# Decoder block on eight cores: other first loads, two-row biases, weight pieces one tile later, memory tokens in four loads

## Chip, cores and metric

The kernel runs on all 8 cores of one Trainium2 chip. The metric is device time in microseconds of the slowest core. Each core does the same program on its own 16 of the 128 sequences, with no exchange between cores.

## What is computed

`x` is 128 sequences of 128 tokens of width 256; `ctx` is a memory of the same shape.

```python
def attn(x):                      # 16 heads of width 16
    Q, K, V = heads(x @ Wq.T + bq), heads(x @ Wk.T + bk), heads(x @ Wv.T + bv)
    s = Q @ K.T / 4 + sigmoid(et_gate) * time_bias[clip(j - i)] + is_gate
    return merge(softmax(s) @ V) @ Wo.T + bo      # merged in (head, sequence, token) order
def xattn(x, mem):                # no biases on q, k, v
    return merge(softmax(heads(x @ Wq.T) @ heads(mem @ Wk.T).T / 4) @ heads(mem @ Wv.T)) @ Wout.T + bout
def ffn(x):                       # FP4 rounding in blocks of 16, of inputs, weights and h
    h = silu(q4(x) @ q4(w_gate).T) * (q4(x) @ q4(w_up).T)
    return q4(h) @ q4(w_down).T
x = layernorm(x + attn(x)); x = layernorm(x + xattn(x, ctx)); out = layernorm(x + ffn(x))
```

## The kernel before, in words

One tile is one sequence. The program is written out by hand for each engine, in order; semaphores tie the engines together. SyncE (SP) issues all DMAs, on one queue. Sums need more bits than one fp16 has, so an operand is kept as a high and a low fp16 part: ScalarE (ACT) writes the high part, VectorE (DVE) or GpSimd (POOL) the low part, and TensorE (PE) adds three products.

**First loads** (L227 to L243). `small` holds the identity, head parity, gates, the biases `bq_bk` (copied to all 128 partitions), `bv`, the time bias, `bo` and `bout`. SP issues its first 646 columns, then `Wq` and `Wk` together, four tiles of `xt`, the rest of `small`, `Wv` and `Wo`, four more tiles of `xt`, the FFN weights in three loads, the other tiles of `xt`, `wcross` and two tiles of `x`: 7.7 MB in all.

**Biases.** A bias enters a product as a matmul of `ones` with a 128-row fp16 tile in which one row holds the high part and another the low part. DVE makes `qk_bias` from all 128 rows of `bq_bk`, with `gates` columns 2 and 3 as row masks (L989 to L993), and `out_bias` for `bo` and `bout` in the same way (L1010 to L1014), the latter ahead of the first tile's maxima.

**Loop A, the self attention** (17 turns; turn i does tile i and the end of tile i-1). Per tile: PE writes the scores (`first_scores`), DVE reduces them to maxima (`maxima`, L970, two of 1.22 us), ACT writes the score banks anew with the bias (`seed`), PE turns the maxima (L337), adds the products (L323) and the shift (L330), ACT takes the exponentials (L611), PE projects v (L300) and, in the next turn, multiplies by v (L347). PE projects q and k of tile i+1 in between; ACT and DVE copy their two parts (L601, L606, L946, L951). SP stores the context of each tile (L254) after DVE wrote it (`ctxn_a`).

Beside it, loop A prepares later weights. The FFN weights come in 12 pieces of 384 columns. DVE rounds piece i to FP4 in turn i, 0 to 11 (L927 to L937, L1041), POOL undoes the magic constant and scales it (L840, L841), PE turns piece f = i - 3 (`fill`, L383), ACT and DVE copy it to `wgu` or `wdn` (L676, L1027). In turns 10 to 12 ACT writes the high part of three cross weights, and DVE the low part a turn later (L941).

**Memory tokens.** `mem_t` lies in the bytes of `wraw`, the raw FFN weights: tiles 4n to 4n+3 cover pieces up to 3, 6, 8 and 11. In SP's loop, at i = 12, four loads of 512 KB (L252) are issued together, once all 12 pieces are rounded. Their first use is ACT's copy of tile 0 (L642) in turn 13.

**Then** PE projects keys and values of the memory beside the end of loop A and the start of loop B, in which the cross attention, the FFN and three norms run as a five-stage pipeline over the tiles (20 steps). The change does not touch loop B.

At the start PE writes all score banks with 16 matmuls of `ones` (L405), after POOL has done all its memsets (`init_done`). ACT's first instruction is the tanh of the gate (L655), which brings a table load with it.

## Time and profile before

| | us |
|---|---|
| median of three runs | 496.62 (495.77 to 512.71) |
| profiled run | 494.8 |
| its span, the slowest core (core 7) | 493.3 |
| the other cores' spans | 487.4 to 493.0 |
| DVE busy | 382.7 (78%) |
| PE busy | 406.3 (82%) |
| ACT busy | 304.0 (62%) |
| POOL busy | 181.1 (37%) |

A span runs from a core's first instruction to its last; the profiled run's time is 1.5 us more than its longest span. Busy shares are averages over stages with different limits, so they say where to look and not what an edit is worth. "issue" in a row means that the engine waited for nothing that the profile shows. The column PEclk is the granted TensorE clock, 1.00 for 2.4 GHz and 0.50 for 1.2 GHz. Queue q1 carries the kernel's own DMAs, q8 and q14 carry instructions.

### The profile page before, as it was taken

What the parts mean: (1) busy time and instruction counts of PE and PEld (TensorE: products, weight loads), DVE (VectorE), ACT (ScalarE), POOL (GpSimd) and SP (SyncE); (2) the same over time, 40 slices, a digit from 0 to 9 for tenths busy, and PEclk for the clock granted to TensorE, in tenths of its full rate; (3) what the DMA queues carried; (4) which work ended last, traced back from release to release, by engine and by line L of the source; (5) the groups of instructions that cost most, each with busy time, mean ns of one, the idle gap of its engine ahead of it and who ended that gap; (6) DMA issues with size and microseconds to landing.
All of it is one profiled execution on the core that took longest, in us unless ns stands there. A gap on an engine that the chain in (4) does not pass through costs nothing.

```text
span 493.3 us, 17300 instructions; the slowest of 8 cores (487.4 to 493.3 us)
## 1 busy us (share of the span) xinstructions
PE 406.3 (82%) x5876; PEld 293.1 (59%) x5876; DVE 382.7 (78%) x972; ACT 304.0 (62%) x595; POOL 181.1 (37%) x303
## 2 busy tenths in 40 slices
PE   1599888888979876879988888898888889778884
PEld 1466666665757754656666665666556566555452
DVE  3789898989644343489989988998898899888772
ACT  2377878687966566555675576567557657654132
POOL 1023232323012332015446534644653563355321
PEclk9789999999989999799999999999999999998889
DMA  7932121211442210010011011011101100000000
GB/s 205 297 124 24 14 24 16 23 13 20 62 138 25 35 44 23 2 24 23 3 33 25 12 35 33 3 35 34 22 15 34 35 3 12 13 12 2 12 11 23
DMA packets 42325, 19.00 MB, mean 39 GB/s; under 512 B 34048, under 2 KB 40192, under 8 KB 42112
## 3 DMA queue, kind: packets, MB, share of 16 engines
q1 hardware_dynamic: 42240, 17.90, 15.9%
q8 instruction: 49, 0.80, 0.7%
q14 instruction: 36, 0.29, 0.2%
HBM read 13.70 MB, written 4.19 MB: 36 GB/s over the span
## 4 chain that ended last, share of the span: by engine, by line
DVE 34%; issue 23%; PE 23%; POOL 10%; ACT 5%; DMA 2%; DVEq 2%; POOLq 1%; ACTq 0%; SPq 0%
DVE mx L970 8%; POOL hq L879 4%; PE work L284 3%; PE scores L483 3%; DVE tg L1099 2%; POOL tg L870 2%; PE work L359 2%; PE work L398 2%; PE work L300 2%; DVE xn_c L1099 2%; DMA xt_a<-xt 2%; PE work L347 2%; DVE q L946 2%; PE work L492 1%; POOL rstd_f L849 1%
## 5 line engine op out<-in xcount | busy, mean ns | idle before, releaser
L970 DVE TENSOR_REDUCE mx<-scores 128x8 bf16<-128x1024 f32 x64 | 76.8, 1224 | 7.6 <-PE scores L313 7.6
L611 ACT ACTIVATE e<-scores 128x1024 f32<-128x1024 f32 x64 | 62.4, 1035 | 7.3 <-PE scores L330 7.1
L483 PE MATMUL scores<-wgu,xqt 128*128 128x352 f16 x384 | 66.2, 316 | 0.0
L870 POOL TENSOR_TENSOR tg<-tg,hm 128x352 f32<-128x352 f32 x30 | 31.4, 1046 | 78.0 <-DVE tg L1112 78.0
L483 PEld LDWEIGHTS scores<-wgu,xqt 128*128 128x128 f16 x384 | 36.8, 99 | 19.7 <-issue 0.4
L492 PE MATMUL work<-wdn,hqt 128*128 128x256 f16 x288 | 39.5, 289 | 7.6 <-ACT hqt L783 7.6
L783 ACT ACTIVATE hqt<-work 128x768 f16<-128x768 f16 x32 | 24.2, 808 | 32.0 <-PE work L359 32.0
L636 ACT ACTIVATE scores<-bias_kq 128x1024 f32<-128x1024 f32 x32 | 32.8, 1024 | 17.7 <-DVE mx L970 17.6
L601 ACT ACTIVATE q<-work,qk_scale 128x256 f16<-128x256 f32 x96 | 40.5, 482 | 3.3 <-PE work L284 2.7
L347 PE MATMUL work<-e,v 128*32 128x128 f32 x1024 | 37.1, 285 | 4.2 <-issue 2.8
L840 POOL TENSOR_TENSOR wnorm<-wnorm,wmagic 128x384 f32<-128x384 f32 x12 | 11.9, 996 | 72.8 <-DVE wnorm L1041 72.8
L492 PEld LDWEIGHTS work<-wdn,hqt 128*128 128x128 f16 x288 | 27.4, 102 | 16.9 <-issue 12.8
L720 ACT ACTIVATE hq<-hq 128x352 f16<-128x352 f32 x32 | 15.9, 497 | 32.1 <-POOL hq L872 28.1
L347 PEld LDWEIGHTS work<-e,v 128*32 128x32 f32 x1024 | 27.4, 113 | 9.6 <-issue 7.0
L284 PE MATMUL work<-xt_a,wself 128*128 128x128 f16 x384 | 32.3, 236 | 0.0
L732 ACT ACTIVATE xqt<-scores 128x256 f16<-128x256 f32 x32 | 12.5, 391 | 24.6 <-PE scores L366 18.9
L284 PEld LDWEIGHTS work<-xt_a,wself 128*128 128x128 f16 x384 | 27.6, 107 | 0.0
L879 POOL TENSOR_TENSOR hq<-hq 128x352 f16<-128x352 f32 x30 | 25.6, 852 | 2.2 <-ACT hq L720 1.7
L872 POOL TENSOR_TENSOR hq<-tg,hs 128x352 f32<-128x352 f32 x30 | 23.6, 785 | 6.3 <-POOL tg L870 6.0
L359 PE MATMUL work<-ident,hq 128*128 128x128 f16 x192 | 13.3, 218 | 14.2 <-POOL hq L879 14.2
L353 PE MATMUL work<-small_sb,ct 128*128 128x128 f32 x128 | 20.4, 283 | 3.1 <-ACT ct L751 3.0
L946 DVE SCALAR_TENSOR_TENSOR q<-work,qk_scale,q 128x256 f16<-128x256 f32 x32 | 13.9, 477 | 11.4 <-ACT k L606 11.4
(163 smaller groups left out, 1029.3 us busy)
## 6 DMA issues: line engine op xcount, KB each, us to landing
wraw<-w_ffn SPq DMA_DIRECT2D x3, 768.0 KB, 16.4
xt_a<-xt SPq DMA_DIRECT2D x4, 512.0 KB, 15.6
x_o<-x SPq DMA_DIRECT2D x16, 128.0 KB, 3.0
ctx_dram<-ctx SPq DMA_DIRECT2D x16, 128.0 KB, 3.4
wraw<-ctxt SPq DMA_DIRECT2D x4, 512.0 KB, 8.8
att<-ctx_dram SPq DMA_DIRECT2D x16, 128.0 KB, 3.3
out<-y_sb SPq DMA_DIRECT2D x16, 128.0 KB, 1.8
wself<-w_self SPq DMA_DIRECT2D x2, 512.0 KB, 8.6
```

Of the source, the lines that this page charges most:

```text
L284: ins = pe.matmul(to[:, cols], w[:, w_part, c // KC, kc, (c % KC) * P:(c % KC + 1) * P], src[:, x_part, kc, :], start=(not biased and kc = ...
L347: ins = pe.matmul(to[c0:c0 + ROWS, (h // 4) * P:(h // 4 + 1) * P], a.v[:, side, h, :], a.e[:, g, idx, :], start=True, stop=True)
L483: ins = pe.matmul(scores[:, 2 * half + kind, 0:HALF], xqt16[:, x_part, c, :], wgu[:, w_part, c, at:at + HALF], start=(x_part + w_part + c ...
L492: ins = pe.matmul(bank[0][:, 0:D], hqt16[:, h_part, c * P:(c + 1) * P], wdn[:, w_part, c, :], start=(n == 0 and c == 0), stop=(n == len(PA ...
L601: ins = act.activation(flat(a.q[:, side, part, m, :, :]), src[:, 0:KC * P], ACT.Copy, scale=qk_scale[:, m:m + 1])
L611: act.activation(t.e[:, 2 * pair:2 * pair + 2, :, :].rearrange("p g h n -> p (g h n)"), scores[:, 2 * pair:2 * pair + 2, :].rearrange("p g ...
L636: return act.activation(scores[:, 2 * pair:2 * pair + 2, :].rearrange("p g (h n) -> p (g h) n", n=P), table[:, :].unsqueeze(1).broadcast_t ...
L783: act.activation(hqt16[:, part, :], bank[part].bitcast(F16)[:, 0:IP], ACT.Copy)\
L870: link(pool.tensor_tensor(tg[:, half, :], tg[:, half, :], hm[:, half, :], ALU.subtract))
L879: pool.tensor_tensor(hq16[:, 1, to], hq[:, half, :], hq16[:, 0, to], ALU.subtract)\
L946: ins = dve.scalar_tensor_tensor(flat(a.q[:, side, 1, m, :, :]), src[:, 0:KC * P], qk_scale[:, m:m + 1], flat(a.q[:, side, 0, m, :, :]), A ...
L970: dve.tensor_reduce(at[:, 2 * pair:2 * pair + 2, :, 0], scores[:, 2 * pair:2 * pair + 2, :].rearrange("p g (h k) -> p g h k", k=P), AX_X, ...
```

## The change

The first loads become smaller and come in another order: identity, parity and gates alone (134 columns), `Wq`, one tile of `xt`, `Wk`, `bq_bk` for two partitions (0 and 32) only, the rest of `small`, three tiles of `xt`, then as before. The fourteen issues before the loop become eighteen. The biases are made on the two rows that are used, with the other rows set to zero by POOL once; `out_bias` is made in turn 13. PE starts when `ones` is set, runs 60 more matmuls of `ones` into a free bank, and projects q of tile 0 before the low part of `Wk` is there. ACT's table is loaded ahead of any data, by a tanh of a constant. Piece p is prepared in turn p + 1, and the memory tokens are loaded in four parts, after the stores of tiles 3, 6, 8 and 11.

```diff
+FIRST_PIECE = 1
+MEM_LOAD = {4: (0, 3), 7: (1, 6), 9: (2, 8), 12: (3, 11)}
+WARM = 60
...
@@ block.sync
-            first = SMALL["bq_bk"].stop
+            first, rest = SMALL["bq_bk"].start, SMALL["bq_bk"].stop
             sp.dma_start(small_sb[:, 0:first], small[:, 0:first]).then_inc(s["first_in"], 16)
-            sp.dma_start(wself[:, 0:2, :, :], w_self[:, 0:2]).then_inc(s["wqk_in"], 16)
-            sp.dma_start(xt_a[:, 0:XT_LOAD, :, :], xt[:, 0:XT_LOAD]).then_inc(s["xt_in0"], 16)
-            sp.dma_start(small_sb[:, first:SMALL_WIDTH], small[:, first:SMALL_WIDTH]).then_inc(s["small_in"], 16)
+            sp.dma_start(wself[:, 0, :, :], w_self[:, 0]).then_inc(s["wq_in"], 16)
+            sp.dma_start(xt_a[:, 0, :, :], xt[:, 0]).then_inc(s["xt_in_first"], 16)
+            sp.dma_start(wself[:, 1, :, :], w_self[:, 1]).then_inc(s["wk_in"], 16)
+            for row in (0, ROWS):
+                sp.dma_start(small_sb[row:row + 1, first:rest], small[row:row + 1, first:rest])\
+                  .then_inc(s["bqk_in"], 16)
+            sp.dma_start(small_sb[:, rest:SMALL_WIDTH], small[:, rest:SMALL_WIDTH]).then_inc(s["small_in"], 16)
+            sp.dma_start(xt_a[:, 1:XT_LOAD, :, :], xt[:, 1:XT_LOAD]).then_inc(s["xt_in0"], 16)
...
-                if i == PIECES:
-                    sp.wait_ge(s["wq_rounded"], PIECES)
-                    for n in range(TILES // XT_LOAD):
-                        tiles = slice(n * XT_LOAD, (n + 1) * XT_LOAD)
-                        sp.dma_start(mem_t[:, tiles, :], ctxt[:, tiles]).then_inc(s["mem_in" + str(n)], 16)
+                if i in MEM_LOAD:
+                    n, rounded = MEM_LOAD[i]
+                    sp.wait_ge(s["wq_rounded"], rounded)
+                    tiles = slice(n * XT_LOAD, (n + 1) * XT_LOAD)
+                    sp.dma_start(mem_t[:, tiles, :], ctxt[:, tiles]).then_inc(s["mem_in" + str(n)], 16)
@@ block.tensor
-            pe.wait_ge(s["init_done"], 1)
+            pe.wait_ge(s["ones_set"], 1)
...
-            pe.wait_ge(s["first_in"], 16)
+            for n in range(WARM):
+                pe.matmul(bank[3][:, 0:P], ones[:, :], ones[:, :], start=True, stop=True)
+            pe.wait_ge(s["bqk_done"], 1)
             pe.wait_ge(s["w_split"], 1)
-            project_qk_a(0, 0, 2 * KC).then_inc(s["qk_a"], 1)
+            project_qk_a(0, 0, KC)
+            pe.wait_ge(s["w_split"], 2)
+            project_qk_a(0, KC, KC).then_inc(s["qk_a"], 1)
@@ block.scalar
+            act.wait_ge(s["eps_set"], 1)
+            act.activation(warm[:, :], eps[:, :], ACT.Tanh)
+            act.wait_ge(s["wq_in"], 16)
+            high_weights(wself16, wself, 0, 1)
+            act.wait_ge(s["xt_in_first"], 16)
+            high_of_x(0)
+            act.wait_ge(s["wk_in"], 16)
+            high_weights(wself16, wself, 1, 1)
             act.wait_ge(s["first_in"], 16)
             act.activation(sig[:, 0:1], gates[:, 0:1], ACT.Tanh, scale=0.5).then_inc(s["sig_tanh"], 1)
-            act.wait_ge(s["wqk_in"], 16)
-            high_weights(wself16, wself, 0, 2)
-            high_of_x(0)
+            heads_a(0)
+            high_of_x(1)
             act.wait_ge(s["wvo_in"], 16)
             high_weights(wself16, wself, 2, 1)
-            heads_a(0)
-            high_of_x(1)
@@ block.vector, ahead of and in loop A
+            low_weights(wself16, wself, 0, 1, 1)
+            dve.wait_ge(s["bqk_in"], 32)
             dve.wait_ge(s["init_done"], 1)
...
+            high, low = slice(0, 1), slice(ROWS, ROWS + 1)
+            dve.tensor_scalar(qk_bias[high, :], bq_bk[high, :], W_SCALE, None, ALU.mult)
+            link(dve.tensor_scalar(qk_high[low, :], bq_bk[low, :], W_SCALE, None, ALU.mult))
+            dve.scalar_tensor_tensor(qk_bias[low, :], bq_bk[low, :], W_SCALE, qk_high[low, :], ALU.mult, ALU.subtract)\
+               .then_inc(s["bqk_done"], 1)
+            low_weights(wself16, wself, 1, 1, 2)
...
-                if i < PIECES:
+                p = i - FIRST_PIECE
+                if 0 <= p < PIECES:
...
+                if p == PIECES:
+                    out_rows = small_sb[:, SMALL["bo"].start:SMALL["bout"].stop]
+                    dve.tensor_copy(flat(out_bias)[high, :], out_rows[high, :])
+                    link(dve.tensor_copy(out_high[low, :], out_rows[low, :]))
+                    dve.tensor_tensor(flat(out_bias)[low, :], out_rows[low, :], out_high[low, :], ALU.subtract)\
+                       .then_inc(s["sums_done"], 1)
```

POOL's side of a piece moves in the same way. Three places in the order of instructions matter below. First, TensorE at the program's start, before (L284 is a product of the projection, L313 the first scores of tile 0):

```order
L405 MATMUL scores<-ones 128x128 x16
L281 MATMUL work<-ones,qk_bias 128x128
L284 MATMUL work<-xt_a,wself 128x128 x6
L281 MATMUL work<-ones,qk_bias 128x128
L284 MATMUL work<-xt_a,wself 128x128 x6
```

and now:

```order
L414 MATMUL scores<-ones 128x128 x16
L417 MATMUL work<-ones 128x128 x60
L290 MATMUL work<-ones,qk_bias 128x128
L293 MATMUL work<-xt_a,wself 128x128 x6
L290 MATMUL work<-ones,qk_bias 128x128
L293 MATMUL work<-xt_a,wself 128x128 x6
```

Sixty matmuls, each with a weight load of its own, stand ahead of the first projection. Second, VectorE ahead of the first maxima, before (L946 and L951 are the low parts of q and k of tile 0, L927 begins piece 0):

```order
L946 SCALAR_TENSOR_TENSOR q<-work,qk_scale,q 128x256 x2
L951 SCALAR_TENSOR_TENSOR k<-work,k 128x256
L1010 CAST out_bias<-small_sb 128x256
L1011 TENSOR_TENSOR out_mid<-small_sb,out_bias 128x256
L1012 TENSOR_SCALAR out_mid<-out_mid,small_sb 128x256
L1014 SCALAR_TENSOR_TENSOR out_bias<-out_bias,small_sb,out_mid 128x256
L1010 CAST out_bias<-small_sb 128x256
L1011 TENSOR_TENSOR out_mid<-small_sb,out_bias 128x256
L1012 TENSOR_SCALAR out_mid<-out_mid,small_sb 128x256
L1014 SCALAR_TENSOR_TENSOR out_bias<-out_bias,small_sb,out_mid 128x256
L970 TENSOR_REDUCE mx<-scores 128x2x4 x2
L927 TENSOR_REDUCE wblock<-wraw 128x24
```

and now (L963 is the low part of `Wv`, L992 the maxima):

```order
L968 SCALAR_TENSOR_TENSOR q<-work,qk_scale,q 128x256 x2
L973 SCALAR_TENSOR_TENSOR k<-work,k 128x256
L963 SCALAR_TENSOR_TENSOR wself<-wself 128x512
L992 TENSOR_REDUCE mx<-scores 128x2x4 x2
L968 SCALAR_TENSOR_TENSOR q<-work,qk_scale,q 128x256 x2
L973 SCALAR_TENSOR_TENSOR k<-work,k 128x256
L1070 SCALAR_TENSOR_TENSOR v<-work,small_sb 128x16x16
L992 TENSOR_REDUCE mx<-scores 128x2x4 x2
L949 TENSOR_REDUCE wblock<-wraw 128x24
```

The eight bias instructions and the first piece have left tile 0; the low part of `Wv` stands right ahead of its maxima. Third, SyncE in loop A, now:

```order
L263 DMA ctx_dram<-ctx 128x16x16 [waits ctxn_a] x4
L261 DMA wraw<-ctxt 128x1024 [waits wq_rounded]
L263 DMA ctx_dram<-ctx 128x16x16 [waits ctxn_a] x3
L261 DMA wraw<-ctxt 128x1024 [waits wq_rounded]
L263 DMA ctx_dram<-ctx 128x16x16 [waits ctxn_a] x2
L261 DMA wraw<-ctxt 128x1024 [waits wq_rounded]
L263 DMA ctx_dram<-ctx 128x16x16 [waits ctxn_a] x3
L261 DMA wraw<-ctxt 128x1024 [waits wq_rounded]
```

Each load of memory tokens stands behind a context store; before, twelve stores were followed by all four loads.

## Rows read from the trace of the kernel before

**Rows 1.** Spans and mean granted clock of the cores.

```profile
core 1: 491.3 us, clock 0.973
...
core 5: 487.4 us, clock 0.989
...
core 7: 493.3 us, clock 0.965
```

**Rows 2.** Timeline of core 7 to the third maxima: start, length, engine, line, operation.

```profile
14.24 0.63 ACT L621 ACTIVATE wself<-wself 128x512 f16<-128x512 f32 x1 [3.06 <-DMA wself<-w_self]
...
17.59 0.28 DVE L1010 CAST out_bias<-small_sb 128x256 f16<-128x256 f32 x1
...
21.16 2.35 DVE L970 TENSOR_REDUCE mx<-scores 128x8 bf16<-128x1024 f32 x2
...
27.49 1.30 PE L300 MATMUL work<-wself,xt_a 128*128 128x256 f16 x6
...
29.85 2.36 DVE L970 TENSOR_REDUCE mx<-scores 128x8 bf16<-128x1024 f32 x2 [0.53 <-PE scores L313]
...
37.67 1.22 DVE L970 TENSOR_REDUCE mx<-scores 128x8 bf16<-128x1024 f32 x1
```

**Rows 3.** Timeline of VectorE, core 7, turns 11 and 12 of loop A.

```profile
112.66 2.35 DVE L970 TENSOR_REDUCE mx<-scores 128x8 bf16<-128x1024 f32 x2
...
121.48 2.35 DVE L970 TENSOR_REDUCE mx<-scores 128x8 bf16<-128x1024 f32 x2
...
126.96 0.88 DVE L946 SCALAR_TENSOR_TENSOR q<-work,qk_scale,q 128x256 f16<-128x256 f32 x2 [2.07 <-ACT k L606]
...
129.17 1.22 DVE L970 TENSOR_REDUCE mx<-scores 128x8 bf16<-128x1024 f32 x1
```

**Rows 4.** Timeline of core 7 at turns 13 and 14: SP's loads, TensorE, VectorE.

```profile
129.78 3.29 SPq L252 DMA_DIRECT2D wraw<-ctxt  x4
...
136.87 2.35 DVE L970 TENSOR_REDUCE mx<-scores 128x8 bf16<-128x1024 f32 x2
...
140.17 1.08 PE L347 MATMUL work<-e,v 128*32 128x128 f32 x32 [2.44 <-issue]
...
141.26 0.85 PE L284 MATMUL work<-xt_a,wself 128*128 128x128 f16 x6
...
148.40 1.22 DVE L970 TENSOR_REDUCE mx<-scores 128x8 bf16<-128x1024 f32 x1
```

**Rows 5.** Windows, core 1: length, busy us (instructions) by engine, PEclk, DMA share, GB/s.

```profile
135.82:143.57 7.75, 7.54 (x149) 5.11 (x147) 4.85 (x10) 6.70 (x12) 1.30 (x3) 1.00 0.27 52
...
181.00:202.00 21.00, 16.57 (x206) 12.22 (x207) 8.97 (x21) 10.62 (x21) 4.07 (x9) 0.67 0.05 14
```

**Rows 6.** DMA queues of core 7, 131 to 137.7 us.

```profile
q1 hardware_dynamic: 1327, 1.12, 86.4%
```

**Rows 7.** DMA queues of core 7, 137.7 to 142 us.

```profile
q8 instruction: 2, 0.03, 3.0%
```

**Rows 8.** DMA queues of core 7, 0 to 137.7 us, and on the page over the span.

```profile
q8 instruction: 16, 0.26, 0.8%
...
q8 instruction: 49, 0.80, 0.7%
```

**Rows 9.** Windows of core 7 from its first instruction: PE and PEld instructions so far.

```profile
0.00:27.40 27.40, 11.99 (x148) 9.72 (x148) 15.38 (x37) 8.69 (x15) 3.08 (x15) 0.83 0.89 263
0.00:31.50 31.50, 16.06 (x206) 11.97 (x206) 18.52 (x42) 11.26 (x19) 5.58 (x18) 0.84 0.81 244
0.00:34.30 34.30, 18.64 (x275) 14.31 (x279) 20.93 (x48) 14.05 (x23) 5.58 (x18) 0.85 0.75 224
0.00:137.70 137.70, 111.28 (x2108) 81.16 (x2109) 111.31 (x247) 97.66 (x164) 34.00 (x53) 0.96 0.34 77
```

**Rows 10.** DMA queues of core 7 at the start: 20 to 27, then 28.9 to 30 us.

```profile
q1 hardware_dynamic: 573, 2.54, 99.1%
...
q8 instruction: 1, 0.02, 5.2%
```

More of the change, by code:

```diff
@@ L118, in build @@
         out_bias = sb("out_bias", [P, 2, D], F16)
-        out_mid = sb("out_mid", [P, 2, D])
+        out_high = sb("out_high", [P, 2 * D], F16)
+        warm = sb("warm", [P, 1])
         neg_half = sb("neg_half", [P, 1])
@@ L624, in high_of_x @@
             def high_of_x(i):
-                act.wait_ge(s["xt_in" + str(i // XT_LOAD)], 16)
+                if i:
+                    act.wait_ge(s["xt_in" + str(i // XT_LOAD)], 16)
                 act.activation(flat(xt16_a[:, i % 2, 0, :, :]), flat(xt_a[:, i, :, :]), ACT.Copy)\
@@ L1006, in _ @@
             dve.tensor_scalar(bias_kq[:, :], bfull[:, P:2 * P], 4.0, None, ALU.mult).then_inc(s["bias_done"], 1)
[L1007 removed]
             low_heads_a(0)
[L1009 to L1016 removed]
+            low_weights(wself16, wself, 2, 1, 3)
             for i in range(TILES + 1):
```

54 lines of the change are left out of this document (22 added, 32 removed).

## The prediction

> **What bounds the kernel now.** I read the views in this order: the spans of the cores, the timeline of the first 38 us, the chain of waits through loop A, then the places in it where a turn is longer than its neighbours.
>
> Core 7 sets the time with 493.3 us, but core 1 has 491.3 and core 5 487.4 [rows 1]. So a term counts only as far as it moves the slowest core.
>
> At the start VectorE reaches its first maxima at 21.16 us, the second at 29.85 and the third at 37.67 [rows 2]; I call them T0, T1 and T2. From there to turn 11 VectorE is the bound of loop A: with a weight piece, a fill and a cross weight a turn takes 121.48 - 112.66 = 8.82 us. Without a piece it takes 129.17 - 121.48 = 7.69 us, in which VectorE waits 2.07 us for ScalarE's keys [rows 3]; there the loop through PE and ScalarE binds.
>
> One turn stands out. On core 7 turn 14 comes 148.40 - 136.87 = 11.53 us after turn 13, and in it TensorE stands still for 2.44 us with the word "issue": no engine is late. Then it runs at half speed (six 128-column matmuls in 0.85 us) [rows 4]. On core 1 the same turn takes 7.75 us [rows 5]. What was missing were instructions: from 131 to 137.7 us only the kernel's own queue moved data, and the instruction queue q8 came through after 137.7 [rows 6, 7]. In those microseconds the four loads of memory tokens, issued from 129.78 to 133.07 us [rows 4], fill the queue with 2 MB.
>
> **How much TensorE holds.** q8 brings 0.80 MB in 49 transfers over the span [rows 8], for 5876 matmuls and as many weight loads (section 1 of the page), so a block holds 11752 / 49 = 240 of them. When TensorE ran dry it had begun 2108 + 2109 = 4217 [rows 9], with 16 blocks fetched [rows 8]: 4217 - 16 x 240 = 377 were there from the start. That fits the first 31.5 us, with 412 begun [rows 9] and the first q8 block in the window from 28.9 to 30 us [rows 10]: it came a little over a microsecond before it was needed.
>
> **The change, part by part, on core 7.**
>
> *First loads and biases.* The maxima of tile 0 will wait last for the low part of `Wv`, made from a load that landed at 14.24 [rows 2]. Ahead of and in that load stand 4234 columns of 512 bytes instead of 4742, 0.26 MB less; at 2.54 MB in 7 us [rows 10] that is 0.7 us, so 13.5. ScalarE's high part 0.63 [rows 2], VectorE's low part about the same, 0.1 between: T0 = 14.9, 6.3 earlier. The eight bias instructions (17.59 to 21.16 [rows 2]) are gone from the path; their three short successors lie in turn 13, under the 2.07 us wait [rows 3]; without that cover they would cost about 1 us. The table load and the 60 warm matmuls run while the first loads are under way; they cost no time of their own.
>
> *Piece 0 out of turn 0, a piece into turn 12.* Turn 12 goes from 7.69 to 8.82 us: **+1.1**. Turn 0 took 8.69, with v products at 1.30 us for six [rows 2]; without a piece and at the full clock it would take about 7.6, like turn 12 today [rows 3]. If nothing else came in, T1 would be 22.5, 7.3 earlier than now.
>
> *Something does come in.* The 60 warm matmuls bring 60 weight loads, 120 instructions or half a block, ahead of all work. The first fetched block is then needed after 377 - 120 = 257 of today's instructions: before 27.4 us, where 296 are begun [rows 9], near the v products of tile 0 that start at 27.49 [rows 2], about 6 us after T0, so at 21. It is asked for a block earlier, in the first projection at 9 to 10 us by my estimate, early in the 7.7 MB of loads. The second block is needed after 497, between 31.5 and 34.3 us [rows 9]; I take 33.9, 4.05 after T1. In the new time that is 26.5, and the loads still run to about 29. No row shows how long a fetch waits at 10 us, so I bound it. Below: in turn 13 the block was asked for about a block (some 6 us) before TensorE ran dry and was served no sooner than 137.7, so it waited 6 us or more; from 10 us that is 16, and the first block is no stall. Above: it is served when the loads are through, after 28.9 [rows 10]. From service to the next matmul took 140.17 - 137.7 = 2.5 us [rows 4]. By the upper bound the v products start at 31.4 and T1 is 33.8, 3.9 later than now. For the second block both bounds agree, since its request comes at 20 us or later and joins what is served at 28.9 today: TensorE has it at 31.4, and T2 = 31.4 + (37.67 - 33.9) = 35.2. I take that, as the two bounds meet in it: **-2.5** at T2 instead of -7.3.
>
> *Memory tokens in four loads.* The backlog of 2 MB becomes 0.5 MB at a time, and the stall of turn 13 goes: 11.53 - 7.7 = 3.8 us on core 7. On the slowest core less: core 1 has no such stall and still 491.3 us, since its clock is at 0.67 of full from 181 to 202 us [rows 5]. If some core has that again the slowest gains 493.3 - 491.3 = 2.0, if none 3.8. I take **-2.8**. What the small loads can cost: the one after tile 6's store meets a request of TensorE's, by my count 30 instructions behind that store. Bounds nothing and one stall of 2.4 [rows 4]; it waits for a quarter of the bytes, so **+0.4**.
>
> **Sum.** -2.5 + 1.1 - 2.8 + 0.4 = -3.8 on a span of 493.3: 489.5, or 491.0 for a profiled run. The median shown is 1.8 above the profiled run's 494.8, so the median after is 496.62 - 3.8 = 492.8.
>
> **Rivals.**
>
> *Instruction fetches are not held up at the start* (chance 0.18). Then the whole gain of T1 stays: -7.3 + 1.1 - 2.8 = -9.0, 487.6. For it: the fetch at 29 us today cost nothing. Against it: that fetch came only as the loads ended, and turn 13 shows a fetch held up by the same kind of load. The Trainium skill speaks for this rival: "Runtime: NRT & Kernel Launch", Instruction fetch mechanics, has the sequencer fetch the next 16 KiB block during the current one, with the cost mostly hidden, and "DMA: Bandwidth & Descriptors", Queues, rings and completion order, has each DMA engine go round its queues packet by packet, so that a fetch would wait for one packet. By these pages the time is this rival's 487.6; the trace disagrees in turn 13, where it waited over 6 us.
>
> *The first block comes only when the loads are through* (0.17), the other side. v of tile 0 waits until 31.4, T1 is 3.9 later: +3.9 + 1.1 - 2.8 + 0.4 = +2.6, 499.2, slower than before. The point from which it decides: a service later than about 26 us, where T1 is no longer earlier than now. For it: no q8 transfer from 20 to 27 us. Against it: today's first request comes late, so its wait says little of one made at 10.
>
> *Another core takes over* (0.15). The slowest core gains nothing from the memory loads, since one that starts late also meets the low clock from 181 us, as core 1 does now [rows 5]: -2.5 + 1.1 + 0.4 = -1.0, 495.6.
>
> *My forecast* has 0.5, with its own range of 490 to 495.
>
> **Chances.** Two per cent, about what a measurement of this kernel can tell from no change, is 9.9 us: 486.7 or 506.6. Below 486.7 lies some half of the first rival, where the memory term is 3.8: 0.1. Above 506.6 only the second rival with further stalls: 0.02. The range of 487 to 498 takes in the first rival's value and the third's, and leaves out the second's and the tails, 2 in 10.
>
> **What the profile after would show.** The first maxima at 14 to 16 us; TensorE idle with "issue" in turn 0 or 1, ending at 30 to 32, with the first q8 transfer ahead of it; the third maxima at 33 to 36; turn 12 at 8.8 us; turns 13 and 14 at 7.7 on every core, with no "issue" above 1 us. Wrong it would be if the third maxima came at 30 (the first rival), if T1 came after 30 (the second), or if turn 8 grew by over 1 us.

## The result, and the profile after

| | before | after |
|---|---|---|
| median, us | 497.25 (495.77 to 512.71) | 491.62 (490.66 to 493.12) |
| ratio to before | | 0.9899, 95% interval 0.9855 to 0.9944 |
| profiled run, us | 494.8 | 493.1 |
| slowest core's span, us | 493.3 | 491.6 |
| mean span of the eight cores, us | 491.1 | 488.8 |

The change is worth 1.0%, or 5.0 us by the ratio. That is inside the 2% which I took as about what can be told from no change, but the interval leaves out 1. I had forecast 492.8 us and -3.8. The 512.71 us of before was a slow execution, as any kernel here has now and then, and all ratios are of the others.

A word on counting. Turn 0 begins with the first maxima, at 21.16 us in [rows 2]. The turn with the stall, 136.87 to 148.40 us [rows 4], is then turn 14. The texts on record call it turn 13 in places, a slip; the times beside it are right.

Core 7 after the change. The columns are start, length, engine, line and operation, and in brackets the idle time before and who ended it. First the timeline up to the third maxima, which answers [rows 2]:

```profile
15.75 0.63 ACT L634 ACTIVATE wself<-wself 128x512 f16<-128x512 f32 x1 [2.51 <-DMA wself<-w_self]
16.49 0.69 DVE L963 SCALAR_TENSOR_TENSOR wself<-wself 128x512 f16<-128x512 f32 x1 [3.06 <-ACT wself L634]
17.10 2.35 DVE L992 TENSOR_REDUCE mx<-scores 128x8 bf16<-128x1024 f32 x2
...
19.60 0.59 PE L346 MATMUL work<-ident_bf,mx 128*128 128x128 bf16 x4 [3.65 <-DVE mx L992]
...
25.80 2.36 DVE L992 TENSOR_REDUCE mx<-scores 128x8 bf16<-128x1024 f32 x2 [0.48 <-PE scores L322]
...
31.86 0.40 PE L332 MATMUL scores<-q,k 32*128 32x128 f16 x16 [1.51 <-issue]
...
35.13 2.36 DVE L992 TENSOR_REDUCE mx<-scores 128x8 bf16<-128x1024 f32 x2 [0.56 <-PE scores L322]
```

T0 is 17.10 us (before 21.16), T1 25.80 (29.85), T2 35.13 (37.67). Of 4.1 us won at T0, 2.5 are left at T2, because TensorE stands still for want of instructions before 31.86. The DMA queues of core 7 show what it waited for; the windows are 16 to 18, 18 to 28.9 and 28.9 to 31 us:

```profile
q1 hardware_dynamic: 146, 0.79, 101.5%
q8 instruction: 1, 0.02, 3.0%
...
q1 hardware_dynamic: 808, 3.47, 94.9%
...
q1 hardware_dynamic: 157, 0.17, 22.7%
q8 instruction: 1, 0.02, 2.8%
```

One block came at 16 to 18 us. For the next 10.9 us only the kernel's own loads moved, at 95% of the DMA engines' time, and the second block came when they were through.

The later turns of VectorE on core 7, which answer [rows 3, 4]:

```profile
110.52 2.35 DVE L992 TENSOR_REDUCE mx<-scores 128x8 bf16<-128x1024 f32 x2
...
119.33 2.35 DVE L992 TENSOR_REDUCE mx<-scores 128x8 bf16<-128x1024 f32 x2
...
128.15 2.35 DVE L992 TENSOR_REDUCE mx<-scores 128x8 bf16<-128x1024 f32 x2
...
135.84 2.35 DVE L992 TENSOR_REDUCE mx<-scores 128x8 bf16<-128x1024 f32 x2
...
143.53 2.35 DVE L992 TENSOR_REDUCE mx<-scores 128x8 bf16<-128x1024 f32 x2
```

Turn 12 takes 8.82 us instead of 7.69, as it now prepares a piece. Turn 14 takes 7.69 instead of 11.53: the stall is gone, on all cores. Turn 15 thus starts at 143.53, 4.87 us earlier than before. But the span is only 1.7 us shorter, so 3.2 us are lost behind it. The spans, which answer [rows 1]:

```profile
core 1: 485.7 us, clock 0.985
...
core 4: 485.3 us, clock 0.981
core 5: 491.2 us, clock 0.964
...
core 7: 491.6 us, clock 0.966
```

And the windows of core 7 and core 4 from 181.5 us (length, busy us and instructions by engine, then PEclk), which answer [rows 5]:

```profile
181.50:188.40 6.90, 6.26 (x61) 4.97 (x58) 0.58 (x2) 4.22 (x7) 1.26 (x3) 0.51 0.01 2
188.40:195.20 6.80, 4.14 (x49) 3.05 (x48) 4.84 (x11) 2.67 (x7) 1.93 (x6) 1.00 0.14 39
195.20:202.00 6.80, 6.10 (x101) 4.31 (x99) 3.55 (x10) 3.58 (x6) 0.48 (x1) 0.50 0.02 4
```

```profile
181.50:188.40 6.90, 6.28 (x80) 4.78 (x77) 1.96 (x6) 3.46 (x9) 0.74 (x2) 0.83 0.02 5
188.40:195.20 6.80, 3.43 (x79) 2.55 (x78) 6.15 (x14) 3.75 (x8) 1.67 (x4) 1.00 0.13 40
195.20:202.00 6.80, 6.52 (x78) 4.94 (x77) 2.70 (x8) 3.74 (x9) 0.00 (x0) 1.00 0.00 0
```

Core 7 has two stretches at 1.2 GHz (granted clock 0.50) there, core 4 none after 188.4. Cores 2, 3, 5 and 7 have the two stretches and need 346.5 to 348.1 us from the start of turn 15 to the end; cores 0, 1, 4 and 6 need 343.9 to 344.5. Before, only core 1 had it (347.8 against 343.6 to 344.9).

### The profile page after: what moved, and what is told of

It is laid out like the page before. It is cut to its first block, busy times and chain, and to the rows that moved or that the text cites. A ratio compares the mean times of both kernels' runs of the same rounds, so it can differ in the third digit from the quotient of the medians.

```text
span 491.6 us, 17424 instructions; the slowest of 8 cores (485.3 to 491.6 us)
## 1 busy us (share of the span) xinstructions
PE 408.0 (83%) x5936; PEld 293.5 (60%) x5936; DVE 381.4 (78%) x967; ACT 303.9 (62%) x597; POOL 182.2 (37%) x305
## 4 chain that ended last, share of the span: by engine, by line
DVE 38%; issue 25%; PE 17%; POOL 10%; ACT 4%; DMA 2%; DVEq 2%; SPq 1%; POOLq 0%; ACTq 0%
DVE mx L992 8%; POOL hq L901 4%; DVE tg L1121 3%; PE work L293 2%; DMA wself<-w_self 2%; POOL tg L892 2%; PE work L368 2%; PE work L309 2%; DVE xn_c L1121 2%; DVE q L968 2%; PE work L303 1%; POOL rstd_f L871 1%; PE scores L322 1%; DVE xn_c L1155 1%; DVE xn_c L1158 1%
## 5 line engine op out<-in xcount | busy, mean ns | idle before, releaser
L992 DVE TENSOR_REDUCE mx<-scores 128x8 bf16<-128x1024 f32 x64 | 76.8, 1224 | 8.3 <-PE scores L322 8.1
L496 PE MATMUL scores<-wgu,xqt 128*128 128x352 f16 x384 | 65.1, 313 | 0.0
L892 POOL TENSOR_TENSOR tg<-tg,hm 128x352 f32<-128x352 f32 x30 | 31.4, 1047 | 78.0 <-DVE tg L1134 77.9
L650 ACT ACTIVATE scores<-bias_kq 128x1024 f32<-128x1024 f32 x32 | 32.8, 1025 | 14.2 <-DVE mx L992 14.1
L739 ACT ACTIVATE hq<-hq 128x352 f16<-128x352 f32 x32 | 15.9, 498 | 33.1 <-POOL hq L894 29.1
L293 PE MATMUL work<-xt_a,wself 128*128 128x128 f16 x384 | 29.8, 225 | 0.0
L368 PE MATMUL work<-ident,hq 128*128 128x128 f16 x192 | 13.3, 218 | 15.7 <-POOL hq L901 14.2
L293 PEld LDWEIGHTS work<-xt_a,wself 128*128 128x128 f16 x384 | 25.3, 101 | 0.0
L368 PEld LDWEIGHTS work<-ident,hq 128*128 128x128 f16 x192 | 11.0, 97 | 21.1 <-issue 21.1
```

Source lines behind the costliest of these rows:

```text
L293: ins = pe.matmul(to[:, cols], w[:, w_part, c // KC, kc, (c % KC) * P:(c % KC + 1) * P], src[:, x_part, kc, :], start=(not biased and kc = ...
L368: ins = pe.transpose(to16[:, (first + c) * P:(first + c + 1) * P], src[:, part, c * P:(c + 1) * P], ident16[:, :])
L496: ins = pe.matmul(scores[:, 2 * half + kind, 0:HALF], xqt16[:, x_part, c, :], wgu[:, w_part, c, at:at + HALF], start=(x_part + w_part + c ...
L650: return act.activation(scores[:, 2 * pair:2 * pair + 2, :].rearrange("p g (h n) -> p (g h) n", n=P), table[:, :].unsqueeze(1).broadcast_t ...
L892: link(pool.tensor_tensor(tg[:, half, :], tg[:, half, :], hm[:, half, :], ALU.subtract))
L992: dve.tensor_reduce(at[:, 2 * pair:2 * pair + 2, :, 0], scores[:, 2 * pair:2 * pair + 2, :].rearrange("p g (h k) -> p g h k", k=P), AX_X, ...
```

## Experiments

A single profiled span moves by some us with the clock, so this table gives, beside the medians, means over the eight cores of one profiled run, in us: the first and the third maxima, the start of turn 15, and the rest from there to the end. The ratio compares the medians of a kernel and of before on the same chip.

| kernel | T0 | T2 | turn 15 | rest | slowest span | median | ratio (95%) |
|---|---|---|---|---|---|---|---|
| before | 21.1 | 37.4 | 146.5 | 344.6 | 493.3 | 497.25 | 1 |
| after | 16.2 | 34.4 | 142.8 | 346.0 | 491.6 | 491.62 | 0.9899 (0.9855 to 0.9944) |
| e1_no_warm | 16.0 | 32.8 | 141.3 | 345.0 | 488.4 | 492.67 | 0.9889 (0.9852 to 0.9926) |
| e2_wide_warm | 16.0 | 32.2 | 140.7 | 345.4 | 491.3 | 491.56 | 0.9867 (0.9809 to 0.9925) |
| e3_paced | 15.7 | 31.7 | 141.7 | 344.8 | 490.0 | 490.04 | 0.9843 (0.9791 to 0.9896) |
| e4_piece0 | 15.9 | 34.1 | 141.6 | 344.9 | 489.9 | 491.81 | 0.9883 (0.9820 to 0.9946) |
| e5_before_mem4 | 21.2 | 37.5 | 144.4 | 344.6 | 491.4 | 493.19 | 0.9922 (0.9906 to 0.9939) |
| e6_before_shift | 21.0 | 37.4 | 145.4 | 345.1 | 492.5 | 494.0 (one run) | |
| e7_fill | 16.9 | 34.0 | 142.5 | 344.0 | 490.0 | 490.81 | 0.9870 (0.9850 to 0.9891) |
| e8_best | 14.0 | 32.6 | 141.8 | 344.0 | 489.1 | 490.34 | 0.9860 (0.9842 to 0.9878) |
| e9_spread | 15.8 | 31.8 | 140.4 | 345.1 | 488.4 | 490.25 | 0.9847 (0.9787 to 0.9908) |
| e10_mem_together | 16.1 | 34.0 | 143.1 | 344.5 | 489.8 | 491.28 (one run) | |
| e11_best2 | 15.7 | 32.1 | 140.0 | 344.5 | 487.5 | 487.17 | 0.9788 (0.9748 to 0.9829) |

In time only e11 stands clear of the changed kernel; the intervals of e1 to e9 all overlap with its 0.9855 to 0.9944, and e6 and e10 have one run each. So what the other experiments tell is read from the turns of the profiled runs, and not from the medians.

**My theory.** TensorE's instructions come in blocks of about 240; one is asked for some way ahead and waits behind what SP has put into its queue. The start is bounded by that, turn 14 before was too, and what comes out at the end depends on the low clock of loop B. **The rivals.** The pauses are collisions of loads with operands, whatever instruction stands there; or they are not caused by this kernel's loads at all; and the low clock costs nothing.

### The stall at the start

**e1.** The changed kernel without its warm matmuls, so that every later instruction stands half a block earlier in the stream:

```diff
-WARM = 60
+WARM = 0
```

> The changed kernel without its 60 warm matmuls. Theory (TensorE runs dry because a block of its instructions waits about 7 us behind the loads): the first fetched block is asked for 120 instructions later, in turn 0 at about 20 us, is served near 28 to 30 and usable 2.3 us later, but needed at T1 + 1.7 = 27.5; so the stall does not go, it moves to the start of turn 1 and grows to 3 or 4 us, and the third maxima come at 37 to 37.7 instead of 35.1: about 2 us slower than the changed kernel. Rival (the pause in turn 1 is contention of the loads with TensorE's reads, or the low clock): instructions do not count, the third maxima stay at 35 or move only by the clock.

This missed. The pause did move, from the products of turn 1 to its projection (on core 1, from 29.74 us to 27.13), but it didn't grow: 0.97 to 2.03 us on four cores instead of 1.5 to 2.5 us on seven. A fifth core paused for 1.10 us in turn 2. T2 came 1.6 us earlier, not later. The DMA queues of core 1 from 16 to 22, 22 to 24 and 24 to 27 us, and then its TensorE:

```profile
q1 hardware_dynamic: 385, 2.02, 99.0%
...
q1 hardware_dynamic: 133, 0.51, 89.9%
...
q1 hardware_dynamic: 219, 1.10, 100.7%
q8 instruction: 1, 0.02, 1.9%
```

```profile
27.13 0.22 PE L290 MATMUL work<-ones,qk_bias 128*128 128x128 f16 x1 [2.03 <-issue]
```

The block came at 24 to 27 us, in the midst of the loads at 100.7% of their share. So a fetch isn't held until the loads are through. How long it waited is an estimate, as no row shows the request: I put it about 200 of TensorE's recorded instructions ahead of the first one of the missing block. By that count this block was asked for at about 19 us, and the wait is 3 to 6 us over the cores. My expectation rested on a longer one.

**e2.** The same columns of warm-up in a quarter of the instructions:

```diff
-            for n in range(WARM):
-                pe.matmul(bank[3][:, 0:P], ones[:, :], ones[:, :], start=True, stop=True)
+            for n in range(WARM // 4):
+                pe.matmul(bank[3].rearrange("p (g n) -> p g n", n=P), ones[:, :],
+                          ones[:, :].unsqueeze(1).broadcast_to([P, 4, P]), start=True, stop=True)
```

> The 60 warm matmuls of 128 columns become 15 of 512: the same time on TensorE, 90 instructions fewer. Theory: the first block is asked for at about 15 us and needed at 27, the second is asked for at 27 and needed at 32.8, both are there in time; no pause with the word issue in turns 0 and 1, third maxima at 33.6 instead of 35.1, the kernel 1.5 us faster than the changed one. Rival (contention or clock): the pause of 1.5 us in turn 1 stays, since loads and clock are the same.

Seven of eight cores have no pause of 0.9 us or more in turn 1, and T2 is 32.2 us instead of 34.4. VectorE on core 0, the first three maxima:

```profile
14.31 2.35 DVE L993 TENSOR_REDUCE mx<-scores 128x8 bf16<-128x1024 f32 x2
21.46 2.36 DVE L993 TENSOR_REDUCE mx<-scores 128x8 bf16<-128x1024 f32 x2 [0.44 <-PE scores L322]
...
29.43 2.35 DVE L993 TENSOR_REDUCE mx<-scores 128x8 bf16<-128x1024 f32 x2
```

The columns are the same and only 90 instructions are gone. Turn 1 falls from 9.5 to 8.2 us as a mean over the cores, and those 1.3 us are the pause. The other 0.9 us at T2 came before it, mostly in turn 0, which took 7.15 us on the three cores with a granted clock of 1.00 there and 8.3 to 8.8 on the others; whether the edit brought that, no run shows. The time did not fall by the 1.5 us that I expected: core 7 has T2 at 34.75 and the low clock of loop B, and its span is 491.3 us.

**e3.** SP waits before it issues the later loads, each for the load two ahead of it:

```diff
             for n, name in enumerate(("gate_in", "up_in", "down_in")):
+                sp.wait_ge(s[("wvo_in", "xt_in1", "gate_in")[n]], 16)
...
             for n in range(2, TILES // XT_LOAD):
+                sp.wait_ge(s[("up_in", "down_in")[n - 2]], 16)
...
+            sp.wait_ge(s["xt_in2"], 16)
             sp.dma_start(wcross[:, :, :, :], w_cross).then_inc(s["wcross_in"], 16)
```

> The changed kernel with SyncE waiting before each of the later first loads (gate, up and down weights, the last two loads of xt, wcross) until the load two before it has landed, so that at most about 1.3 MB are queued. Theory: a fetch waits 2 to 4 us instead of 7, the second block is there before it is needed at 29.8; no pause in turn 1, third maxima at 33.6, 1.5 us faster. Rival (contention): the loads run longer, to some 35 us, so TensorE pauses as much or more.

T2 falls to 31.7, but on cores 1, 3, 4 and 5 the pause comes back a block later. Core 1, with q8 served in the window from 33 to 35.5 us:

```profile
36.80 0.79 PE L335 MATMUL scores<-q,k 32*128 32x128 f16 x44 [2.48 <-issue]
```

Pacing keeps the queue short but lengthens the loading to 36 us, so it meets one more fetch. Of the 2.7 us at T2, 1.2 are left at turn 3 (41.0 against 42.2).

**e9.** That suggested to take the loads out of the start altogether. The later ones, 4 MB, are issued one by one between the context stores:

```diff
+            load_ffn(0, "gate_in")
...
             for i in range(TILES):
+                if i == 1:
+                    load_ffn(1, "up_in")
+                if i == 2:
+                    load_xt(2)
+                if i == 3:
+                    load_ffn(2, "down_in")
+                if i == 5:
+                    sp.dma_start(wcross[:, :, :, :], w_cross).then_inc(s["wcross_in"], 16)
+                if i == 6:
+                    load_xt(3)
+                if i == 8:
+                    for o in range(2):
+                        sp.dma_start(x_o[:, o, :], x[o]).then_inc(s["x_in" + str(o)], 16)
```

> The changed kernel with 4 MB of its first loads (two thirds of the FFN weights, the last eight tiles of xt, wcross, x) issued one by one between the context stores of tiles 0 to 8, instead of in the first 15 us. Theory (a fetch waits behind what SP has put into the queue by then): the queue is empty from about 18 us; the fetch that TensorE asks for at 23 us is served within 2 us instead of 6, no "issue" pause stands in turn 1, the third maxima come at 32 us as a mean over cores instead of 34.4, and nothing is given back later, since no load is above 1 MB; turn 14 starts 2 us earlier, and the time falls by 1 to 3 us from 491.6: 489 to 490.5. Rival (single loads of 0.5 to 1 MB hold up fetches as well): issue pauses of 1 to 3 us in turns 2 to 7 behind the loads, and turn 14 no earlier than in the changed kernel. Second rival (the wait is not from the kernel's own loads): the fetch still waits 5 to 7 us and the pause stays at 31 to 32 us.

It came as the theory had it. On core 0 nothing is in any queue from 18 to 24.3 us, and the block comes in the next window, 24.3 to 25.5; by the count of e1 it was asked for at 22.1:

```profile
DMA packets 0, 0.00 MB, mean 0 GB/s; under 512 B 0, under 2 KB 0, under 8 KB 0
```

```profile
q8 instruction: 1, 0.02, 6.1%
```

```profile
24.48 2.36 DVE L1005 TENSOR_REDUCE mx<-scores 128x8 bf16<-128x1024 f32 x2 [0.76 <-PE scores L335]
...
32.48 2.35 DVE L1005 TENSOR_REDUCE mx<-scores 128x8 bf16<-128x1024 f32 x2
```

By the same count a fetch into an empty queue takes 2.3 to 3.5 us over the eight cores, against 4.6 to 7.1 for the same block in the changed kernel. Had the request come earlier or later in the stream, both would move together, and the 2 to 4 us between them would stay. No core has an "issue" pause of 0.9 us or more, at the start or later in loop A (the longest is 0.78 us, in turn 13 of core 6). T2 is 2.6 us earlier, of which 1.5 are in turn 1 and the rest ahead of it. Turn 15 starts 2.4 us earlier, so the loads of up to 1 MB beside loop A cost at most 0.2 us together. Both rivals of this expectation fall.

### The stall of turn 14

**e5.** The kernel before with the memory tokens in four loads, and nothing else:

```diff
+MEM_LOAD = {4: (0, 3), 7: (1, 6), 9: (2, 8), 12: (3, 11)}
...
-                if i == PIECES:
-                    sp.wait_ge(s["wq_rounded"], PIECES)
-                    for n in range(TILES // XT_LOAD):
-                        tiles = slice(n * XT_LOAD, (n + 1) * XT_LOAD)
-                        sp.dma_start(mem_t[:, tiles, :], ctxt[:, tiles]).then_inc(s["mem_in" + str(n)], 16)
+                if i in MEM_LOAD:
+                    n, rounded = MEM_LOAD[i]
+                    sp.wait_ge(s["wq_rounded"], rounded)
+                    tiles = slice(n * XT_LOAD, (n + 1) * XT_LOAD)
+                    sp.dma_start(mem_t[:, tiles, :], ctxt[:, tiles]).then_inc(s["mem_in" + str(n)], 16)
```

> The kernel before, with the memory tokens in four loads as in the changed kernel and nothing else. Theory (instructions held up behind the 2 MB of loads): turn 13 falls from 11.5 us to 7.7 on cores 0, 2, 3, 6 and 7, with no "issue" pause of TensorE in turns 12 to 14; the first three maxima stay where they are (21, 30 and 37.5 us as a mean over cores); turn 14 starts at 143.5 to 145 us on every core instead of up to 148.4. The slowest core then gains 2 to 3.8 us, as far as the low clock between 181 and 202 us falls on a late core: 493 to 495 us, ratio 0.993 to 0.996. Rival (the four loads only shift the stall): a pause of over 1.5 us appears in turn 8, 9 or 12 and the time stays within 0.3% of before.

VectorE on core 7:

```profile
136.64 2.35 DVE L971 TENSOR_REDUCE mx<-scores 128x8 bf16<-128x1024 f32 x2
...
144.33 2.35 DVE L971 TENSOR_REDUCE mx<-scores 128x8 bf16<-128x1024 f32 x2
```

7.69 us instead of 11.53 [rows 4], and 7.7 on every core, with no pause in it; all earlier turns are as before. (Turn 15 starts at 143.6 to 146.4 us, a little wider than expected, as cores 0 and 2 have a later T0 in this run.) The time falls by 0.8%, 3.9 us. This part alone is most of what the whole change gives.

**e6.** The kernel before with 60 matmuls of `ones` ahead of its first projection, all DMAs as they are:

```diff
+            for n in range(60):
+                pe.matmul(bank[3][:, 0:P], ones[:, :], ones[:, :], start=True, stop=True)
             pe.wait_ge(s["first_in"], 16)
```

> The kernel before, with 60 more matmuls of ones into a free bank while the first loads are awaited: TensorE's instructions stand 120 places, half a block, further in the stream, and all DMAs stay as they are. Theory (blocks of 240 instructions, the request of a block made about a block ahead): the block whose lack stopped turn 13 is requested half a block, some 4 us, earlier, before the loads of memory tokens go out at 130 us, and turn 13 takes 7.7 us on every core; the next block is requested some 4 us after 130 and a pause of 1 to 3 us may stand in turn 14 in its place. At the start the first q8 block comes earlier in the stream, and waits, as in the changed kernel: a pause of 0 to 2 us in turns 0 to 1, so that the third maxima come at 37.5 to 39 us. Rival (TensorE stands still because the loads and its operands collide, whatever instruction it is at): the pause of 2.4 us stays in turn 13 at 137 to 140 us on the same cores.

TensorE of core 2, and then the same place on core 1:

```profile
136.92 1.08 PE L347 MATMUL work<-e,v 128*32 128x128 f32 x32
...
142.39 1.47 PE L323 MATMUL scores<-q,k 32*128 32x128 f16 x48 [2.41 <-ACT scores L638]
```

```profile
142.25 0.85 PE L323 MATMUL scores<-q,k 32*128 32x128 f16 x48 [2.46 <-issue]
```

The row of core 2 names ScalarE, which ended its part at 141.65, 0.74 us before the products began. On core 1 it had ended 2.5 us before them, and the pause has the word "issue".

Before, core 2 paused for 2.40 us ahead of L347, at 139.29. That place now runs through at 136.92, and the pause is at L323: 64 matmuls further on (32 of L347, 28 of the projection, 4 turned maxima), which with their weight loads is 128 instructions or half a block. How many instructions TensorE had begun when it ran dry is in the windows of core 2 from its first instruction, of the kernel before and of this one (the counts of PE and PEld):

```profile
0.00:139.20 139.20, 111.90 (x2108) 81.29 (x2109) 113.19 (x249) 99.01 (x165) 34.63 (x54) 1.00 0.36 84
```

```profile
0.00:142.30 142.30, 118.30 (x2232) 87.37 (x2232) 113.35 (x249) 100.90 (x169) 34.66 (x54) 0.95 0.35 83
```

4217 before, as on core 7 [rows 9], and 4464 now: 247 more, one block of 240 within a few missing records. A collision of loads with operands would have stayed where it was; the pause follows the block boundary. I had expected the new boundary to lie behind turn 14. It lies inside, so turn 14 takes 7.7 us on three cores and 7.9 to 11.0 on the other five. At the start, fetches came at 15 to 19 us and no pause of 0.9 us followed: with the old first loads TensorE reaches the next boundary late enough.

**e10.** The changed kernel with all four memory loads together:

```diff
-                if i in MEM_LOAD:
-                    n, rounded = MEM_LOAD[i]
+                if i == 12:
+                    sp.wait_ge(s["wq_rounded"], 11)
```

> The changed kernel with the four loads of memory tokens issued together after the store of tile 11, as before. Theory: TensorE's instructions stand as in the kernel before with 60 more matmuls ahead, so a pause of 1.5 to 3 us comes at the block boundary in turn 13 or 14 (at the products of the scores, L332, or at the turn after), on half of the cores or more, and turns 13 and 14 together take 17 to 19 us there instead of 15.4; the slowest core's time is 1 to 3 us above the changed kernel. If the memory part of the change is worth nothing now that the other parts moved TensorE's blocks: 7.7 us for turns 13 and 14 on all cores, and 491 to 492 us.

Core 4:

```profile
134.45 2.35 DVE L992 TENSOR_REDUCE mx<-scores 128x8 bf16<-128x1024 f32 x2
...
143.35 2.36 DVE L992 TENSOR_REDUCE mx<-scores 128x8 bf16<-128x1024 f32 x2 [0.19 <-PE scores L322]
```

```profile
139.93 0.85 PE L332 MATMUL scores<-q,k 32*128 32x128 f16 x48 [1.65 <-issue]
```

The pause stands at the products as expected, on four cores, but it is 1.2 to 1.7 us, turns 13 and 14 together take 16.2 to 16.6 us there instead of 17 to 19, and turn 14 takes 8.3 us on average instead of 7.7. The one run took 491.28 us, not 1 to 3 us more than the changed kernel. Most of the damage was gone before the four loads: before, turn 14 took 9.9 us on average, with the half block of e6 8.8. So the memory part saves 2.2 us of turn 14 on average in the kernel before (e5), and 0.6 us on top of the others: the parts are not additive.

### The piece

**e4.** Pieces in turns 0 to 11 again:

```diff
-FIRST_PIECE = 1
+FIRST_PIECE = 0
```

> The changed kernel with the weight pieces back in turns 0 to 11 (FIRST_PIECE = 0), all else as changed. Both theories of the pause expect no change in it. My sum says that the piece in turn 12 costs 1.1 us and the one in turn 0 lies beside a longer chain through TensorE and ScalarE: turn 12 from 8.82 to 7.69, turns 0 and 1 together unchanged, 1.1 us faster. Rival: the piece in turn 0 delays the low parts of q and k, turn 0 grows by about 1 us and nothing is won.

VectorE on core 7, turn 12:

```profile
117.56 2.35 DVE L992 TENSOR_REDUCE mx<-scores 128x8 bf16<-128x1024 f32 x2
125.25 2.35 DVE L992 TENSOR_REDUCE mx<-scores 128x8 bf16<-128x1024 f32 x2
```

7.69 us (9.05 on core 2, which had a granted clock of 0.50 from 118.1 to 121.6 us), and turn 15 starts 1.2 us earlier as a mean over cores. At the start nothing is gained by moving the piece: T1 is 25.1 with it in turn 0 and 24.9 without, T2 34.1 and 34.4. As a side result, turn 8 is back at 8.42 us (8.75 in the changed kernel on core 7) while the memory loads are still in four parts. e5 says the same from the other side: four loads, and turn 8 at 8.41. So the longer turn 8 isn't the price of a small memory load, to which I had charged it. What it is stays open: in e4 turn 11 is now as much longer, 9.17 us instead of 8.82, and in both places VectorE stands for 0.53 us instead of 0.17 ahead of L958, on every core.

### The low clock

**e7.** The changed kernel with matmuls into a free bank where TensorE waits for the maxima and the shift in tiles 0 and 1 of the cross attention:

```diff
+                    if sc < 2:
+                        stay_warm(ident16[:, :], wgu[:, 0, 0, 0:4 * P], (2, 9)[sc])
                     pe.wait_ge(s["max_b0"], sc + 1)
...
                     products(a.q[:, 0], k_b[:, sc], range(GROUPS), False)
+                    if sc == 0:
+                        stay_warm(ident16[:, :], wgu[:, 0, 0, 0:4 * P], 5)
```

> The changed kernel with matmuls into a free bank in the waits of TensorE for the maxima and the shift of tiles 0 and 1 of the cross attention (7 and 9 of 512 columns), and nothing else. Theory (the slowest core is the one whose clock is at 0.5 twice between 181 and 202 us, because TensorE waits 1.3 to 2.0 us ahead of each): the low clock there is gone or down to one stretch of 3.4 us, the rest after turn 14 takes 344 us on every core instead of 348 on four of them, and the slowest core gains 2 to 4 us: 488 to 490 us. Rival (the low clock there costs nothing, as VectorE is the bound in loop B; the late cores are late for something else): the rest stays at 348 on the same cores, and the time stays at 491.6, or rises by up to 1 us as the added matmuls delay the products.

Windows of core 7:

```profile
181.50:188.40 6.90, 5.85 (x71) 3.72 (x69) 0.86 (x3) 5.04 (x10) 1.92 (x3) 1.00 0.01 2
188.40:195.20 6.80, 6.08 (x101) 3.94 (x100) 5.45 (x11) 3.02 (x8) 2.41 (x6) 1.00 0.13 39
195.20:202.00 6.80, 5.17 (x68) 3.82 (x69) 3.34 (x11) 5.14 (x11) 0.00 (x0) 1.00 0.02 4
```

The clock is full from 181 to 202 us, on all cores, and the rest takes 342.8 to 344.8 us on every core instead of up to 348.1. In the changed kernel the four cores with two low stretches need 2 to 4 us more than the others, and that is gone. The time fell less than I expected, 490.81 us against 491.62. In this run the slowest cores are 1 and 7, and they are late from the start (T2 at 36.3 and 36.2 us, mean 34.0).

### Put together

**e8.** The edits of e2, e4 and e7, and the low part of `Wv` moved behind the first maxima:

```diff
-            low_weights(wself16, wself, 2, 1, 3)
...
                     maxima(a, "a", 1, i)
+                if i == 0:
+                    low_weights(wself16, wself, 2, 1, 3)
```

> The changed kernel with four edits: 15 warm matmuls of 512 columns in place of 60 of 128, pieces in turns 0 to 11 again, the low part of Wv behind the first maxima, and the matmuls of the run before it in the waits of the cross attention. By the earlier runs: third maxima at 32 us as a mean over cores (-2.2), turn 12 at 7.7 us (-1.1), the first maxima up to 0.5 us earlier, and 2 to 4 us on the slowest core if the low clock was its bound: 485 to 488 us, ratio 0.978 to 0.983. If the gains at the start are lost later to VectorE or to the low clock: 490 to 491, as in the runs of each edit alone.

It missed. T0 falls by 2.2 us, but T1 only by 0.6, since the v products need `Wv` all the same. T2 is 32.6, 0.4 later than in e2. Behind it turn 2 takes 8.5 us on average instead of 7.8, and turn 12 takes 8.9 to 9.1 us on five cores and 7.7 on three; the five had a granted clock of 0.50 for a stretch that began at 116 to 119 us. Turn 14 takes 8.0 to 8.8 us on cores 4 to 6, with a pause of up to 1.31 us, though the memory loads are in four parts. Turn 15 starts at 141.8, later than in e2 alone.

**e11.** The edits of e2, e4, e7 and e9, without that move.

> The changed kernel with the loads spread as in the first of this call, 15 warm matmuls of 512 columns, pieces in turns 0 to 11 and the matmuls in the waits of the cross attention. By the earlier runs: third maxima at 31.5 us, turns 12 to 14 of 7.7 us, turn 14 starting at 132 us as a mean over cores (135.1 in the changed kernel), and the rest at 343 to 345 us on every core: 486 to 488 us, ratio to before 0.977 to 0.982. If fetches are held up by the loads in turns 1 to 9: 489 to 490.5 us, as in the earlier combination.

487.17 us, ratio 0.9788 (0.9748 to 0.9829): 2.1% under before, as expected, and by the two ratios 1.1% under the changed kernel. Spans of the slowest and a fast core:

```profile
core 4: 482.4 us, clock 0.993
core 5: 487.5 us, clock 0.980
```

T2 is 32.1 and not 31.5. Turn 12 still takes 8.9 and 9.0 us on cores 0 and 1, which had a granted clock of 0.50 from 118.0 and 116.3 us, as the slow turns 12 of e4 and e8. Cores 5 and 6 need 346.4 and 346.3 us for the rest although their clock is 1.00 from 181 to 202 us; why, no run settles.

## Why the prediction was right, and where it was off

The median lies in the forecast range, and most steps held; two sizes were off, one term had the wrong cause, and the end of the kernel cost what the sum had hardly priced. That the median came within 1.2 us of the forecast is in part luck.

**What bounds the kernel: right.** The stall of turn 14 was a missing block of instructions behind 2 MB of loads. e5 removes the loads' backlog and the stall with it, e6 moves the boundary and the stall follows. The restart fits too. The thirteen profiled runs have 50 "issue" pauses of 0.9 us or more between 12 and 150 us, and 48 of them end 2.2 to 2.8 us after a q8 transfer begins. These transfers come some 6.4 us apart (the median), so that is no accident.

**First loads and biases: the size was off.** I had T0 at 14.9 us with `Wv` landing at 13.5. ScalarE got it at 15.75, and T0 was 17.10, outside the 14 to 16 us that I had named. The step that failed is "0.26 MB less; at 2.54 MB in 7 us that is 0.7 us", with a rate taken from 20 to 27 us [rows 10]. In the first 14.3 us core 7 moved 2.94 MB before and only 2.39 MB after: the new loads ran slower. SP also issued `Wv` at 4.57 us instead of 2.90, and 369 of the 1060 packets were under 2 KB, 86 of 841 before. Whether the order, their shapes or the eighteen issues did that, no run separates. (The columns are 4238 and not 4234, which changes nothing.)

**Turn 0 at 7.6 us: off.** It took 8.70. TensorE had stood for 3.65 us ahead of 19.60 us, and ran at a granted clock of 0.52 from 14 to 20.8 us and 0.50 to 24.3, so the full clock that I assumed was not there. Where it was, on cores 1 and 7 of e1, turn 0 took 7.08 us. The windows of core 7:

```profile
14.00:20.80 6.80, 2.89 (x28) 2.64 (x27) 2.96 (x3) 2.91 (x4) 0.05 (x1) 0.52 1.00 364
20.80:24.30 3.50, 3.50 (x66) 2.54 (x64) 1.20 (x3) 2.10 (x5) 0.00 (x0) 0.50 0.98 263
```

These two misses, 3.3 us together, did not reach the sum on core 7: TensorE had to wait for its next block anyway, and the later T1 only made its pause shorter.

**The fetch at the start: right in place and time, too simple in its reason.** I had the restart at 31.4 and T2 at 35.2; they came at 31.86 and 35.13, -2.5 us. The first block was no stall on core 7 (it came at 16 to 18 us) and 1.95 us on core 0. But that both bounds agree, since the second request "joins what is served at 28.9 today", is not a rule: in e1 a block came at 24 to 27 us under full load. Had T1 come at 22.5 as I forecast, the request would have come earlier too, and the block perhaps before the loads were through; that T2 was met all the same is in part luck. By my estimate of the request the wait is 3 to 7 us behind queued loads in e1 and for the second block of the changed kernel, and 2.3 to 3.5 with nothing queued (e9).

Here the Trainium skill can be held against the runs. "Runtime: NRT & Kernel Launch", Instruction fetch mechanics, has the next 16 KiB block fetched during the current one, with the cost mostly hidden. e9 agrees, with no pause of 0.9 us; the changed kernel disagrees under its first loads, with 1.5 to 2.5 us on seven cores. "DMA: Bandwidth & Descriptors", Queues, rings and completion order, has each DMA engine go round its queues packet by packet, typically with 9 to 17 descriptors to a packet. By that a fetch waits for one packet, which I had taken as next to nothing; in the runs it took 2 to 4 us longer behind queued loads than without. Whether that agrees with the page hangs on the size of a packet. The 808 packets in the rows above have 4.3 KB on average, and one engine moved 19.9 KB in a us (3.47 MB in 10.9 us over 16 engines). If each of them is one descriptor, a packet of 9 to 17 takes 1.9 to 3.7 us, an estimate from that page's figure, and the runs agree; if each is a whole packet, it takes 0.2 us and they don't. No run here tells the two apart. The rival that drew on those pages, 487.6 us, did not come about.

**Piece into turn 12, +1.1: right.** 8.82 us against 7.69, and e4 takes it off again.

**Memory tokens in four loads, -2.8: right in kind, small for the median.** Turn 14 lost 3.84 us on core 7 as worked out, and by its ratio e5 alone gives 3.9 us of time. What I did not see is that the half block of warm matmuls would already have shrunk the stall (e10): on average over the cores 0.6 us are left for this part on top of the others.

**One small load at +0.4: the amount came by luck, the cause was another.** Turns 4 and 8 grew by 0.20 and 0.35 us, but not from a load: in e5 the four loads cost nothing. The growth moves when the piece moves (e4), and what it is stays open.

**Another core takes over (0.15): partly.** The forecast had priced the low clock on one late core, with 2.0 us of the memory term left. It caught four cores in the profiled run. On core 7: -2.54 at T2, +0.39 in turns 2 to 11, +1.13 in turn 12, -3.84 in turn 14, and +3.18 in the rest, together -1.7. So on the core that I added up, the terms give -1.7 and not -3.8: the low clock of the rest, which I had put at 1.0 us of the memory term, was the term that was mis-sized, by over 2 us. The medians fell by more because of which executions were profiled: that of before lay 1.8 us under its kernel's usual time, that of the changed kernel 1.5 us above (493.12, the highest of four). What the low clock did in the other executions no trace shows.

## What to carry to other kernels

When an engine stands with "issue" and no one is late, look at the instruction queue in the DMA view: a fetch behind a deep queue of the kernel's own loads came 2 to 4 us later than one into an empty queue, enough to starve an engine that runs through a block in about 7 us. Issue the loads that are needed late beside the work rather than all at the start, which in e9 brought turn 15 forward by 2.4 us; and count what a warm-up adds in instructions, since it moves every later block boundary. When only some cores are slow, read the turn starts of all cores and their clocks before a gain in one place is booked for the whole.
